# Layer-0 attention of a four-layer network: units of two heads, split fp32r values, scores in two row groups; ffn clamp on GpSimd

## What was changed

- A unit is two heads (64 units in all); the scores of both lie in two PSUM banks, and one instruction each does the row maxima, the normalizing and the copy of the transposed probabilities of both.
- The mask, lowered to 0 or -2^30 in bf16, is added by TensorE: an identity times the lowered mask opens the accumulation of the scores. Score matmuls of the two heads alternate between two groups of 32 rows. The exponentials read PSUM.
- The transposed probabilities are split into a high part (ScalarE) and a low part (VectorE), both fp32r. v is stored per head in 128 columns, zero but for the head's 32 (16 of the high part, 16 of the low one), so that the four heads of a group of 128 columns accumulate in the same bank.
- The v projection has 256 columns instead of 512 (the padding is left out). All projections and the output product become jobs at fixed units of the loop; the loop is unrolled.
- GpSimd splits v, clears its zero columns and adds the output bias to x.
- ffn: VectorE only scales and adds the rounding constant; GpSimd clamps, tile by tile, and adds the result to x. ScalarE and TensorE follow by tiles.

```diff
 def stage_l0_attention(nc, sh, d):
+        NU = H // 2
+        UNITS = B * NU
+        NB = 3
+        v_full, v = sb("v_full", [P, TPB, H * DK0]), sb("v", [P, 2, TPB, H, P], F32R)
+        probs, probsT = sb("probs", [P, NB, 2, TPB, S]), sb("probsT", [P, 2, 2, 2, TPB, S], F32R)
+        s_p, turned_p, values_p = [psum[:, 0:2], psum[:, 2:4]], psum[:, 4:6], bank[6]
+        FIRST = [("turn", 0, 4), ("kq", 0, 7), ("kq", 1, 5), ("v", 0, 6), ("kq", 2, 4), ("kq", 3, 7)]
+        SLOTS = {0: ("turn", 0), 1: ("out", 0), 2: ("v", 0), 3: ("kq", 0), 4: ("kq", 1), 6: ("kq", 2), 7: ("kq", 3)}
+        CONTEXT_AT, LOWER_AT, NORM_AT, BIAS_AT = 0, 3, 4, 2
...
         def _(pool):
+            def split_v(b):
+                pool.wait_ge(job_ready, 1 + job_of["v", 0, b])
+                for t in range(TPB):
+                    full = v_full[:, t].rearrange("p (m r e) -> p m r e", r=4, e=DK0)
+                    for r in range(4):
+                        ins = pool.tensor_copy(of_heads(t, b, 0)[r], full[:, :, r])
...
+                        ins = pool.tensor_tensor(of_heads(t, b, 1)[r], full[:, :, r], of_heads(t, b, 0)[r].bitcast(F32), ALU.subtract)
+            def normalize(U):
+                pool.wait_ge(rsums_ready, U + 1)
+                both = probs[:, U % NB].rearrange("p a t s -> p (a t) s")
+                pool.tensor_tensor(both, both, rsums[:, U % 4]..., ALU.mult).then_inc(probs_ready, 1)
...
         def _(dve):
-                dve.tensor_tensor(sm[:, h % 4].rearrange("p t s -> p (t s)"), s_p[h % 2][:], lowered[:], ALU.add)\
-                   .then_inc(s_masked, 1)
-                dve.wait_ge(s_masked, b * H + h + 1)
-                dve.tensor_reduce(negmax[:, h % 4], sm[:, h % 4], AX.X, ALU.max, negate=True).then_inc(max_ready, 1)
+            def row_max(U):
+                dve.wait_ge(s_ps, U + 1)
...
+                dve.tensor_reduce(negmax[:, U % 4]..., s_p[U % 2]..., AX.X, ALU.max, negate=True).then_inc(max_ready, 1)
+            def low_probsT(U):
+                dve.wait_ge(probsT_high, U + 1)
+                dve.tensor_tensor(probsT[:, U % 2, 1]..., turned_p..., probsT[:, U % 2, 0]....bitcast(F32), ALU.subtract)\
+                   .then_inc(probsT_ready, 1)
+            def keep_att(n):
...
+                dve.tensor_copy(attT[:, 2 * (n % 2):2 * (n % 2) + 2]..., values_p).then_inc(att_ready, 1)
...
+            for U in range(UNITS + 1):
+                i, u = divmod(U, NU)
+                if U + 1 < UNITS:
+                    invert_sums(U + 1)
+                if U - 1 in job_at:
+                    low_job(job_at[U - 1])
+                if U < UNITS:
+                    low_probsT(U)
+                if U % 4 == 0 and U:
+                    keep_att(U // 4 - 1)
+                if u == LOWER_AT and i + 1 < B:
+                    lower(i + 1)
+                if U + 3 < UNITS:
+                    row_max(U + 3)
...
         def _(act):
+                for a in range(2):
+                    for t in range(TPB):
+                        act.activation(probs[:, U % NB, a, t], s_p[U % 2][:, a, t * S:(t + 1) * S], ACT.Exp, ...)
...
         def _(pe):
+            def scores(U):
+                if U >= 2:
+                    pe.wait_ge(exp_ready, 4 * (U - 1))
...
+                for a in range(2):
+                    pe.matmul(s_p[U % 2][:, a], sh.ident16[:], lowered[:, b % 2], start=True, stop=False)
                 for t in range(TPB):
                     for hl in range(2):
+                        for a in range(2):
+                            rows = slice((r0 + a) * PAD0, (r0 + a + 1) * PAD0)
+                            ins = pe.matmul(s_p[U % 2][:, a, t * S:(t + 1) * S], qT[rows, m, t * P:(t + 1) * P], kT[rows, hl, m], ...)
+            def turn(U):
+                pe.wait_ge(probs_ready, U + 1)
+                if U:
+                    pe.wait_ge(probsT_ready, U)
...
+                            ins = pe.transpose(turned_p[:, a, at:at + P], probs[:, U % NB, a, t, c * P:(c + 1) * P], sh.ident[:])
+            def values(U):
...
+                for a in range(2):
+                    for c in range(TPB):
+                        for hl in range(2):
+                            ins = pe.matmul(values_p[:, m % 2 * S:(m % 2 + 1) * S], v[:, b % 2, c, 2 * u + a], probsT[:, U % 2, hl, a, c], ...)
...
+            for U in range(UNITS + 1):
+                if U < UNITS:
+                    turn(U)
+                if U:
+                    values(U - 1)
+                if U + 3 < UNITS:
+                    scores(U + 3)
+                if U in job_at:
+                    job(job_at[U])
 def stage_l0_ffn(nc, sh, d):
...
         def _(pool):
+            def clamp(b, rounded, t, rounded_ready, ready):
+                pool.wait_ge(rounded_ready, b * TPB + t + 1)
+                pool.sem_inc(turn, 1)
+                pool.tensor_scalar(rounded[:, t], rounded[:, t], ROUND + QB, ROUND - QB - 1.0, ALU.min, ALU.max).then_inc(ready, 1)
...
         def _(dve):
                 for t in range(TPB):
-                    ins = dve.tensor_scalar(rounded[:, t], x[:, t], inv[:, t:t + 1], QB, ALU.mult, ALU.min)
-                ins.then_inc(steps, 1)
-                dve.wait_ge(steps, b * 5 + 5)
-                dve.tensor_scalar(rounded[:], rounded[:], -QB - 1.0, ROUND, ALU.max, ALU.add).then_inc(ready, 1)
+                    dve.tensor_scalar(rounded[:, t], x[:, t], inv[:, t:t + 1], ROUND, ALU.mult, ALU.add).then_inc(ready, 1)
...
-                dve.tensor_tensor(x_batch(sh, b), x_batch(sh, b), xo[:].rearrange("p t d -> p (t d)"), ALU.add).then_inc(x_done, 1)
```

More of the change, by code:

```diff
@@ new lines, in stage_l0_attention, with plan @@
+        SLOTS = {0: ("turn", 0), 1: ("out", 0), 2: ("v", 0), 3: ("kq", 0), 4: ("kq", 1), 6: ("kq", 2), 7: ("kq", 3)}
+        CONTEXT_AT, LOWER_AT, NORM_AT, BIAS_AT = 0, 3, 4, 2
+        jobs, job_at, job_of = [], {}, {}
+        def plan(kind, m, b, where, U=None):
+            job_of[kind, m, b] = len(jobs)
+            if U is not None:
+                job_at[U] = len(jobs)
+            jobs.append((kind, m, b, where, sum(1 for j in jobs if j[0] in ("turn", "kq")), sum(1 for j in jobs if j[0] == "kq")))
@@ new lines, in stage_l0_attention, with own, of_heads @@
+        for kind, m, where in FIRST:
+            plan(kind, m, 0, where)
+        for U in range(UNITS):
+            i, u = divmod(U, NU)
+            if u in SLOTS:
+                kind, m = SLOTS[u]
+                b = i - 1 if kind == "out" else i + 1
+                if 0 <= b < B:
+                    plan(kind, m, b, 7, U)
+        plan("out", 0, B - 1, 7)
+        def own(ap):
+            return ap.rearrange("p (h two e) -> p h two e", h=H, two=2)[:, :, 0]
+        def of_heads(t, b, low):
+            blocks = v[:, b % 2, t].rearrange("p (m r) (s e) -> p m r s e", r=4, e=DK0)
+            return [blocks[:, :, r, 2 * r + low] for r in range(4)]
@@ L253, in _ @@
-            layernorm_pool(pool, sh, stats_ready, rstd_ready, 0)
-            split_context(0)
[L255 to L258, removed]
+            def split_v(b):
[4 more added lines that the diff above has]
+                        ins = pool.tensor_copy(of_heads(t, b, 0)[r], full[:, :, r])
+                ins.then_inc(v_high, 1)
+                pool.wait_ge(v_high, b + 1)
+                for t in range(TPB):
+                    full = v_full[:, t].rearrange("p (m r e) -> p m r e", r=4, e=DK0)
+                    for r in range(4):
+                        ins = pool.tensor_tensor(of_heads(t, b, 1)[r], full[:, :, r], of_heads(t, b, 0)[r].bitcast(F32), ALU.subtract)
+                ins.then_inc(v_ready, 1)
@@ new lines, in _ @@
+            rstd(0)
+            split_context(0)
+            for b in range(2):
+                pool.memset(v[:, b].bitcast(F32), 0.0).then_inc(v_cleared, 1)
+            rstd(1)
+            pool.wait_ge(v_cleared, 2)
+            split_v(0)
+            normalize(0)
+            for U in range(UNITS):
+                i, u = divmod(U, NU)
+                if U + 1 < UNITS:
+                    normalize(U + 1)
+                if u == CONTEXT_AT and i + 1 < B:
+                    split_context(i + 1)
+                if u == BIAS_AT:
+                    add_bo(i)
+                if u - 1 in SLOTS and SLOTS[u - 1][0] == "v" and i + 1 < B:
+                    split_v(i + 1)
+                if u == NORM_AT and i + 2 < B:
+                    rstd(i + 2)
@@ L296, in invert_sums @@
[L296 to L319, removed]
-                dve.wait_ge(out_ps, b + 1)
-                dve.tensor_tensor(xo[:], tiles(out_p[:]), over_tiles(bo[:]), ALU.add).then_inc(out_read, 1)
-                dve.wait_ge(out_read, b + 1)
-                dve.tensor_tensor(x_batch(sh, b), x_batch(sh, b), xo[:].rearrange("p t d -> p (t d)"), ALU.add).then_inc(x_done, 1)
@@ L333, in _ @@
-            for m in range(M0):
-                low_kq(0, m)
-            for t in range(TPB):
-                keep_v(0, t)
```

(181 more changed lines are left out.)

305 lines of the change are left out of this document (138 added, 167 removed).

## The computation

```python
q, k, v = heads(LN(x) @ Wq + bq), heads(ctx @ Wk + bk), heads(ctx @ Wv + bv)   # 16 heads of 16
s = einsum('bhqd,bhkd->bhqk', q, k) / sqrt(16)
s = where(mask[:, None] == 0, -1e9, s)
x = x + (softmax(s) @ v).transpose(...).reshape(...) @ Wo + bo
def bitlinear(x, W, b):     # ternary weights, activations of 8 bits by the row's largest magnitude
    xq = clip(round(x * (127 / x_scale)), -128, 127) * (x_scale / 127)
    return xq @ Wq.T + b
x = x + bitlinear(gelu(bitlinear(LN(x), W1, b1)), W2, b2)                       # 256 -> 1024 -> 256
```

## The kernel as it stood

| | us |
|---|---|
| median of 3 runs | 2656.42 (2652.99 to 2659.5) |
| profiled execution, its own time | 2662.28 |
| span of the profile | 2660.5 |
| PE busy | 2199.5 (83%) |
| DVE busy | 1520.6 (57%) |
| ACT busy | 1151.9 (43%) |
| POOL busy | 821.5 (31%) |

### One profiled run, no edit

The page is one execution under the profiler, slowest core; times in us unless marked ns, Lnnn a source line. Parts: engine busy times, 40 slices in busy tenths (PEclk is TensorE's granted clock), DMA queues, the critical chain, the costliest instruction groups (busy, mean ns, idle before and its releaser), DMA issues. The chain is left out here.

```text
span 2660.5 us, 38037 instructions
## 1 busy us (share of the span) xinstructions
PE 2199.5 (83%) x12724; PEld 1754.9 (66%) x12724; DVE 1520.6 (57%) x3093; ACT 1151.9 (43%) x2598; POOL 821.5 (31%) x564
## 2 busy tenths in 40 slices
PE   5999999354799998999969997958997898935991
PEld 4666566132677786777758786757997886834881
DVE  4565656586588887777755214573443454463552
ACT  3554556133577776677731452312332222210550
POOL 2332333001444544444420000036223440024404
PEclk8998889666899999999989998969998997965995
DMA  4000000101000000000015101013232121112423
GB/s 166 9 12 8 11 4 0 42 0 64 18 5 9 5 5 25 9 5 9 1 71 186 35 0 48 8 74 107 72 106 97 58 70 50 32 32 91 143 71 105
DMA packets 57754, 123.92 MB, mean 47 GB/s; under 512 B 10749, under 2 KB 36366, under 8 KB 54423
## 3 DMA queue, kind: packets, MB, share of 16 engines
q1 hardware_dynamic: 30454, 86.25, 9.4%
q10 hardware_dynamic: 21024, 19.15, 2.3%
q0 software_dynamic: 6144, 16.79, 2.0%
HBM read 96.46 MB, written 25.69 MB: 46 GB/s over the span
## 5 line engine op out<-in xcount | busy, mean ns | idle before, releaser
L850 POOL TENSOR_TENSOR c_probs<-c_probs,c_rsums 128x1024 f32<-128x1024 f32 x128 | 242.3, 1894 | 259.5 <-DVE c_rsums L936 259.5
L113 POOL TENSOR_TENSOR rstd<-var,minus_half 128x2 f32<-128x2 f32 (+2 forms) x46 | 40.3, 876 | 650.9 <-DVE var L101 650.9
L940 DVE TENSOR_TENSOR c_probsT<-bank,c_probsT 128x1024 fp32r<-128x1024 f32 x128 | 156.1, 1220 | 138.1 <-ACT c_probsT L1056 137.9
L240 POOL TENSOR_TENSOR a_probs<-a_probs,a_rsums 128x512 f32<-128x512 f32 x128 | 133.7, 1045 | 293.4 <-DVE a_rsums L298 293.4
L1051 ACT ACTIVATE c_probs<-bank,c_negmax 128x512 f32<-128x512 f32 x256 | 174.7, 686 | 44.9 <-DVE c_negmax L932 44.2
L1056 ACT ACTIVATE c_probsT<-bank 128x1024 fp32r<-128x1024 f32 x128 | 131.4, 1026 | 82.8 <-PE bank L1190 82.8
L932 DVE TENSOR_REDUCE c_negmax<-bank 128x2 f32<-128x1024 f32 x128 | 156.0, 1219 | 3.1 <-PE bank L1181 1.1
L365 ACT ACTIVATE a_probs<-a_sm,a_negmax 128x256 f32<-128x256 f32 x256 | 127.9, 504 | 61.0 <-DVE a_negmax L294 60.7
L1190 PE MATMUL bank<-ident,c_probs 128*128 128x128 f32 x1024 | 136.8, 277 | 15.3 <-POOL c_probs L850 8.1
L1205 PE MATMUL bank<-c_probsT,c_v 128*128 128x256 f32 x1024 | 141.0, 291 | 9.8 <-DVE c_probsT L940 3.9
L291 DVE TENSOR_TENSOR a_sm<-bank,a_lowered 128x512 f32<-128x512 f32 x128 | 87.2, 681 | 103.7 <-PE bank L433 101.4
(11 more groups left out here) (479 smaller groups left out, 6056.9 us busy)
## 6 DMA issues: line engine op xcount, KB each, us to landing
f_w_stage<-in_L_w SPq DMA_DIRECT2D x9, 2176.0 KB, 8.9
d_pieces<-in_L_tw SPq DMA_DIRECT2D x32, 512.0 KB, 4.4
h_w_stage<-in_L_w SPq DMA_DIRECT2D x8, 1024.0 KB, 5.4
x_sorted<-zero SPq DMA_DIRECT2D x1, 4992.0 KB, 23.8
y_sorted<-h_y ACTq DMA_DIRECT2D x39, 128.0 KB, 1.7
y_sorted<-f_y ACTq DMA_DIRECT2D x38, 128.0 KB, 1.7
h_xs<-x_sorted ACTq DMA_DIRECT2D x35, 128.0 KB, 2.1
f_xs<-x_sorted ACTq DMA_DIRECT2D x34, 128.0 KB, 2.0
```

The costliest lines, as they stand in the source:

```text
L240: pool.tensor_tensor(probs[:, h % 4], probs[:, h % 4], rsums[:, h % 4].unsqueeze(2).to_broadcast([P, TPB, S]), ALU.mult).then_inc(probs_re ...
L850: pool.tensor_tensor(probs[:, U % NB], probs[:, U % NB], rsums[:, U % 4].unsqueeze(2).to_broadcast([P, 2, SK]), ALU.mult)\
L940: dve.tensor_tensor(probsT[:, :, 1, U % TPB], turned_p, probsT[:, :, 0, U % TPB].bitcast(F32), ALU.subtract)\
```

## Timing with the edit

The kernel now needs 3.5% less time.

The kernel took 2565.30 us (median of 4 runs, 2562.72 to 2567.78) beside 2657.96 us for the kernel before on the same chip (4 runs, 2652.99 to 2665.09): a ratio of 0.9649 with a 95% interval of 0.9625 to 0.9674, 92.7 us less. The profiled execution took 2565.82 us, with a span of 2564.0 us.

The account below looks back on a forecast made before the run. The prediction took TensorE to bound layer-0 attention, with the transposed banks as a second limit. From 2656 us it took 100 for attention (108 saved less some 8 for the start) and 12 for the ffn: 2544 us, range 2505 to 2592.

Parts of the forecast that it names:

- The unit's price: Layer-0 attention: TensorE work of a two-head unit, transposes, values, scores and mask, put at 3.5 us against 4.44 for two heads.
- the 3.7 us a unit: Layer-0 attention: two heads go from 4.44 to about 3.7 us, giving about 39 to 41 us a batch.
- why values in fp32r should pay: Layer-0 attention: eight fp32r value matmuls of 256 columns at 0.12 us each, 1 us a unit against 2.
- second limit: Layer-0 attention, one pair of transposed banks: transposes, ScalarE copy, VectorE low part and signals take 3.5 to 3.8 us a unit.
- the start: Start of layer-0 attention: clearing v, splitting it and unfolded first jobs give back some 8 us of 108 saved.
- The ffn: ffn: larger clamp and residual addition move from VectorE to GpSimd, saving 1.5 us a batch, 12 us.
- The way to slower: Attention: GpSimd's normalizing and splits, VectorE blocked, hold units over 6.5 us; kernel near 2670 us; slower 0.04.

## Looking back

### Why the prediction was right, and where its steps were off

The forecast was 2544 us, between 2505 and 2592, and faster; 2565.3 us were measured.

**The main cause.** TensorE sets the pace of layer-0 attention, and a batch now gives it less to do. Over seven batches its busy time went from 354.0 to 244.0 us and the stretch from 377.3 to 277.0 us. Work that was added to TensorE or taken from it moved the end: with values, mask and scores of a unit taken head by head a batch at full clock took 43.7 us instead of 40.7 and the program was 32 us slower (26 by the ratios), and without the mask matmuls a batch took 37.7 us and the program was 26 us faster. The rest of the fall, transposes in runs of eight (0.79 us, against 2 x 0.58) and a v projection of half the columns (1.53 us a batch, against 2.88), is read from the two traces and was not undone by itself. Some 15 of the 110.0 us (an estimate from the granted clocks, 0.93 and 0.96) are the clock and not work, a term that the prediction didn't have; the same code before the change took 377.3 us for its seven batches at 0.93 in one trace and 371.4 at 0.96 in another.

**The unit's price: right for the batch, wrong in parts.** Forecast were 3.5 us of TensorE and a loop of 3.5 to 3.8 us from transposes over the copy to the low part. The trace shows 3.04 and 3.53 us. Transposes were put at 1.16 us and took 0.79, as four more of them in a run cost 0.21 us. Scores were put at 0.9 us and took 0.67, because the two heads sit in different rows: with both in the same rows eight scores took 1.21 us instead of 0.74. Values (1.0 forecast, 1.04) and mask (0.45, 0.54) were close. A batch of 39 to 41 us was forecast, and 39.6 came, in part by luck: the 3.7 us a unit that the prediction took are 0.66 above TensorE's work, or 5.3 us a batch, and in a batch at full clock TensorE stood still for 4.5 us (40.7 long, 36.2 busy), mostly for normalizing, the low part and q.

**The step that failed: why values in fp32r should pay.** The prediction counted one us saved per unit for them. The work did go (1.04 us a unit against 1.73 with fp32 in the same structure), but with the values back in fp32 the program took 2563.5 us, no longer. The split puts VectorE's low part (1.22 us) into the loop that frees the transposed banks, and more work on GpSimd ahead of the normalizing. 32.7 us less of TensorE's busy time in seven batches became 30.8 us more of gaps: with the split TensorE waited 13.2 us for normalizing and 7.6 for the low part, with fp32 values 0.6 for normalizing. Where projections fill the loop the split does pay, 1.4 us a batch at full clock (40.7 against 42.1, not the 6 to 8 that the prediction's terms come to); the first and the last of the seven batches lose it again. The prediction named that loop as a second limit and still credited the saving to it.

**The term that was mis-sized: the start.** The prediction took 108 us off for eight batches and gave back 8 for a longer start. Eight batches at 53.9 - 39.6 = 14.3 us are 114.6 us, and the stage ended 89.9 us earlier: 25 us were given back. All of it lies before the first output addition, which ended 10.4 us later than before (108.4 against 98.0 us) instead of 14.3 earlier; a few of these us are the place of the mark, as the addition now comes about one unit into the next batch. The first transposes of probabilities came 14.2 us later (57.5 against 43.3 us): the eight loads of wo held up the weights by 5.1 us, GpSimd stood for 5.8 us at a step of the next batch while v was ready, and then split v for 4.0 us before it normalized. Clearing v stalled the first normalization of the input until 17.5 us, but the weights came later still, at 21.0. The last batch, in which no projections fill the loop and units take 3.53 us for 3.04 us of work, is in the mean of 39.6 already; it took 28.6 us against 38.8.

**The ffn.** Forecast 12 us; the stage is 10.2 us shorter (167.4 to 157.2). In the program, the ffn alone gave a ratio of 0.9995 with an interval of 0.9968 to 1.0023, so those 10 us are shown in the stage, not at the end. The forecast saving was 112 us and the measured one 92.7. Of the 19 us between them, by the two traces 10 are attention, 2 the ffn, and the other 7 lie between the traces and the program's medians and in stages that weren't changed. That split is no finer than the executions: in another trace the unchanged attention ended 9.3 us earlier (466.0 us instead of 475.3).

**The way to slower didn't come**, but its mechanism exists: VectorE stands still beside GpSimd in some instructions (below), and at its projections TensorE waited 5.6 us of seven batches for q, which comes right behind such an instruction.

### What to carry to other kernels

Before a cheaper matmul form is paid for with work on another engine, look at which loop that work enters: here 33 us less on TensorE became 31 us of waiting. When heads use only 32 rows of the array, put their score matmuls beside each other in different rows, in either order, and keep runs of one kind of matmul long. An unrolled pipeline with jobs in its slots is worth less by its start and its last batch; price both from rows, and look at the order in which each engine reaches the first unit. Before a difference of busy time is called work, compare the granted clocks of the two stretches.

### What the runs showed of the hardware

A clear on GpSimd held VectorE up. Two VectorE instructions that normalize the input, of 128x256 each, lasted 8.92 us together while GpSimd split the context and ran its two memsets of 3.51 us each; in the kernel before, beside the split alone, they lasted 2.03 us, and in other batches one takes 0.4 us. The same shows in the loop, where q's bias is a tensor_scalar in SBUF (duration min/median/max in ns, kernel after):

```profile
L335 DVE TENSOR_SCALAR a_q_bias<-a_q_high,a_low_rows,a_bqs x32: 377/1052/2186, 29.1 to 344.1; 128x256 f32<-128x256 f32 x32
L339 DVE SCALAR_TENSOR_TENSOR a_qT<-bank,a_q_bias x32: 405/408/415, 29.8 to 346.1; 128x256 fp32r<-128x256 f32 x32
```

The first takes up to 2.19 us beside GpSimd's 1.89 us normalizing, the second, of the same size but reading PSUM, never more than 0.42. The Trainium skill's page "SBUF — State Buffer" (SBUF: two separate sides) describes a port pair that VectorE and GpSimd share as an exclusive lock, held for a whole instruction; these durations agree. What it costs the program was not isolated.

Four scores on 32 rows, between matmuls over all 128 rows, cost 0.67 us, and so do eight when the other four use other rows, whether the two heads alternate or follow each other. Eight in the same rows took 1.21 us, against 0.74 for eight in two groups of rows. The gap before each run's weight loads (22.0 us in all, named "issue") stayed when the rows were made the same (23.2).
